# Second attention of a fused two-layer kernel: slot-innermost scores, division behind the sums, early expert chunks, routing by tanh

### Which function is being tuned?

```python
# layer 0: generated linear, attention, router, 8 experts (256 wide); then layer 1:
kx = modulated_linear(x, s, ...)            # 8 batches x 128 tokens x 128
kx = kx.reshape(B, N, 16, 8); q = k = v = kx
scores = einsum('bnhd,bnjd->bnhj', q, k) / sqrt(8)   # 16 x 16 inside each token
A = softmax(scores)
out = einsum('bnhj,bnjd->bnhd', A, v).reshape(B, N, 128)
out = modulated_linear(out, s, ...)          # style in, demodulation behind
# layer 1 experts: top 2 of 8 by softmax, weights divided by their sum
h = gelu(einsum('nc,ech->enh', xf, w1)); y = einsum('enh,ehc->enc', h, w2)   # 512 wide
out = einsum('ne,enc->nc', comb, y)
return x + attention_layer_0 + out
```

### Which lines change?

- Scores are stored head by head with the 16 slots innermost, so that maxima and sums read neighbouring elements. The symmetric copies follow that order.
- The exponentials are no longer divided. The inverse goes through ScalarE (spread to 128 columns), TensorE (transposed), ScalarE (read, times the style), and VectorE multiplies the summed slots by it (`normalised`).
- VectorE takes six slots and GpSimd ten; in the last pair ten and six. VectorE's slots have an exponential of their own, into PSUM.
- Keys are made in groups of 2, 2 and 4 batches, with the bias added last.
- The first products of the first three expert chunks, their gelus and low parts are issued among the last pair's sums, with the gelu table loaded ahead of them; the filling matmuls at the start of the second experts go.
- The second routing picks the two from the logits and takes their weights from tanh of half their gap.
- ScalarE reads layer 0's last combine row, and GpSimd makes its next two weight splits after layer 0's last addition.

The diff, cut to its core:

```diff
+KEY_BANK = (1, 3, 2, 2)
+VALUE_SLOTS = (6, 6, 6, 10)
-START_FILL = (1, 4)
+START_FILL = (1, 0)
+AHEAD = 3
# TensorE
+            def slot_sums(b):
                 if b >= 2:
                     pe.wait_ge(att_read, b - 1)
                 for n in range(H1):
                     if n == 0:
                         pe.wait_ge(prod_near, b + 1)
-                    elif n == NEAR:
+                    elif n == VALUE_SLOTS[b // 2]:
                         pe.wait_ge(prod_far, b + 1)
...
+            def inverse_spread(q):
+                pe.wait_ge(inv_spread, q + 1)
+                if 1 <= q < BATCH // 2 - 1:
+                    pe.wait_ge(inv_read, 2 * q)
+                for t in range(2):
+                    m = mm(INVERSE_AT(q, t), inv_wide[:, q % 2, t, :], C("ident"), is_transpose=True)
+                m.then_inc(inv_tr, 1)
+            for q in range(last):
+                inverse_spread(q)
+                if q >= 1:
+                    output(2 * q - 1)
+                slot_sums(2 * q)
+                if q >= 1:
+                    logits(1, 2 * q - 2)
+                    logits(1, 2 * q - 1)
+                slot_sums(2 * q + 1)
+                output(2 * q)
+            first_product(ahead)
+            slot_sums(2 * last)
+            output(2 * last - 1)
+            inverse_spread(last)
+            first_product(ahead + 1)
+            slot_sums(2 * last + 1)
+            output(2 * last)
+            first_product(ahead + 2)
+            output(2 * last + 1)
+            second_product(ahead)
+            for t in range(2 * last - 2, BATCH):
+                logits(1, t)
             experts(1)
# ScalarE
             def soft(q):
                 act.wait_ge(sub_done, q + 1)
-                activate(pair, pair, ACT.Exp, scale=float(D1) ** -0.5).then_inc(soft_exp, 1)
+                activate(near_soft(q, None), amat[:, q % 2, :, :, 0:VALUE_SLOTS[q]], ACT.Exp,
+                         scale=float(D1) ** -0.5).then_inc(soft_exp, 1)
+                act.wait_ge(soft_exp, q + 1)
+                activate(pair, pair, ACT.Exp, scale=float(D1) ** -0.5).then_inc(soft_all, 1)
+            for q in range(last):
+                inverse_wide(q)
+                inverse_read(q)
+                if q >= 1:
+                    block_output(2 * q - 1)
+                far_scores(q + 1)
+                soft(q + 1)
+                block_output(2 * q)
+            nc.scalar.preload_act_table_set("gelu_and_others")
+            gelus(ahead)
+            inverse_wide(last)
+            block_output(2 * last - 1)
+            inverse_read(last)
+            gelus(ahead + 1)
+            block_output(2 * last)
+            block_output(2 * last + 1)
# VectorE
+            def normalised(b):
+                dve.wait_ge(att_mm, b + 1)
+                dve.wait_ge(inv_read, b + 1)
+                if b >= 2:
+                    dve.wait_ge(mo_mm, BATCH + b - 1)
+                v.tensor_tensor(att_t[:, b % 2, :], bank[4 + b % 2][:, 0:128], inv_t[:, b // 2 % 2, b % 2, :],
+                                ALU.mult).then_inc(att_read, 1)
+            for q in range(last):
                 s = head_products(q + 1)
-                w = exponentials_sum(q)
+                if q >= 1:
+                    normalised(2 * q - 1)
+                inverse(q)
+                near_values(2 * q)
                 near_scores(q + 1, s)
-                w = inverse(q, w)
-                w = weights(q, w)
-                near_values(2 * q, w)
+                near_values(2 * q + 1)
+                normalised(2 * q)
                 s = maxima(q + 1)
-                near_values(2 * q + 1, w)
                 less_maximum(q + 1, s)
             split_output(1, 0)
-            routing(1)
+            near_values(2 * last)
+            normalised(2 * last - 1)
+            near_values(2 * last + 1)
+            inverse(last)
+            lower_part(ahead)
+            normalised(2 * last)
+            lower_part(ahead + 1)
+            normalised(2 * last + 1)
+            second_routing()
+            routed(1)
             experts(1)
# GpSimd
             layer_of_experts(0)
+            pool.wait_ge(x1_done, HALVES)
             split_weights(E + 1)
+            split_weights(E + 2)
             for b in range(BATCH):
-                pool.wait_ge(a_done, b // 2 + 1)
+                pool.wait_ge(soft_all, b // 2 + 1)
```

More of the change, by code:

```diff
@@ L202, in weight_slot, with OUT_BANK, INVERSE_AT @@
             return 512 * (k % 6) if k < E else 1024 * ((k - E + 1) % 3)
+        def OUT_BANK(b):
+            return 0 if b == BATCH - 1 else 6
+        def INVERSE_AT(q, t):
+            return bank[7 if q == BATCH // 2 - 1 else 1][:, SEQ * (t + 1):SEQ * (t + 2)]
         def by_gpsimd(j):
@@ L496, in experts @@
                 for c in range(first, end + LAG):
-                    if c < end:
+                    if c < end and (layer == 0 or c >= first + AHEAD):
                         first_product(c)
@@ L507, in experts @@
                         keep_warm(START_FILL[layer], bank[5])
-                    if c - LAG >= first:
+                    if c - LAG >= first + layer:
                         second_product(c - LAG)
@@ L515, in _ @@
             experts(0)
[L518 to L537, removed]
+            for at, count in ((0, 2), (2, 2), (4, 4)):
+                pe.wait_ge(x1_done, at // PER_HALF + 1)
+                pe.wait_ge(wmod_done, HALVES)
+                dst = bank[KEY_BANK[at // 2]]
+                for b in range(at, at + count):
+                    mm(dst[:, SEQ * (b - at):SEQ * (b - at + 1)], x1[:, SEQ * b:SEQ * (b + 1)], wmod[:, b, :],
+                       start=b == at, stop=False, skip_group_check=True)
+                mm(dst[:, 0:128 * count], C("ident"), view(C("kb"), 0, [[0, count], [1, 128]]),
+                   start=False, skip_group_check=True).then_inc(kx_mm, 1)
+            def slot_sums(b):
                 if b >= 2:
@@ L543, in _, with output @@
                         pe.wait_ge(prod_near, b + 1)
-                    elif n == NEAR:
+                    elif n == VALUE_SLOTS[b // 2]:
                         pe.wait_ge(prod_far, b + 1)
-                    m = mm(bank[3 + b % 2][:, 0:128], prod[:, b % 2, 128 * n:128 * (n + 1)], C("ident"),
+                    m = mm(bank[4 + b % 2][:, 0:128], prod[:, b % 2, 128 * n:128 * (n + 1)], C("ident"),
                            start=n == 0, stop=n == H1 - 1, is_transpose=True)
                 m.then_inc(att_mm, 1)
[L549 to L555, removed]
+            def inverse_spread(q):
[3 more added lines that the diff above has]
+                for t in range(2):
+                    m = mm(INVERSE_AT(q, t), inv_wide[:, q % 2, t, :], C("ident"),
+                           is_transpose=True)
+                m.then_inc(inv_tr, 1)
+            def output(b):
+                pe.wait_ge(att_read, b + 1)
+                if 1 <= b < BATCH - 1:
+                    pe.wait_ge(mo_done, BATCH + b)
+                mm(bank[OUT_BANK(b)][:, 0:SEQ], C("wo_t"), att_t[:, b % 2, :]).then_inc(mo_mm, 1)
+            last = BATCH // 2 - 1
+            ahead = FIRST_CHUNK[JOBS_PER_LAYER]
+            for q in range(last):
[20 more added lines that the diff above has]
+                logits(1, t)
             experts(1)
@@ new lines, in soft, with inverse_wide, inverse_read @@
+                activate(pair, pair, ACT.Exp, scale=float(D1) ** -0.5).then_inc(soft_all, 1)
+            def inverse_wide(q):
+                act.wait_ge(inv_made, q + 1)
+                if q >= 2:
+                    act.wait_ge(inv_tr, q - 1)
+                activate(inv_wide[:, q % 2, :, :].rearrange("p t (h d) -> p t h d", h=H1),
+                         view(inv[:, q % 2, :, :], 0, [[H1, 2], [1, H1], [0, D1]]), ACT.Copy).then_inc(inv_spread, 1)
+            def inverse_read(q):
+                act.wait_ge(inv_tr, q + 1)
+                if q >= 2:
+                    act.wait_ge(att_read, 2 * q - 2)
+                for t in range(2):
+                    activate(inv_t[:, q % 2, t, :], INVERSE_AT(q, t), ACT.Copy,
+                             scale=style[:, 1, 2 * q + t:2 * q + t + 1]).then_inc(inv_read, 1)
@@ L666, in experts, with gap_tanh @@
-            def experts(layer):
[L667 to L679, removed]
-                    if layer == 0 and c in WMOD_AFTER:
[L681 to L686, removed]
+            def gap_tanh():
+                act.wait_ge(rt_sub, 2)
+                activate(rs[:, 5, :, :], rs[:, 4, :, :], ACT.Tanh, scale=0.5).then_inc(rt_exp, 1)
@@ new lines, in gelus @@
+            def gelus(c):
+                j, fc = CHUNK_LIST[c]
+                layer, e, _ = JOBS[j]
+                act.wait_ge(h_mm, c + 1)
+                if c >= 3:
+                    act.wait_ge(y_mm, c - 2)
+                a = CONST_AT["b1"][0] + CHUNKS[0] * e + fc
+                bias = dict(bias=const[:, a:a + 1]) if layer == 0 else {}
+                h = bank[1 + c % 3][:]
```

(179 more changed lines are left out.)

66 lines of the change are left out of this document (33 added, 33 removed).

### What did one profiled run look like?

How to read it: one execution, slowest core, us unless ns; L and a number is a source line. 1 busy time by engine, 2 the same in 40 slices (tenths; PEclk the granted TensorE clock), 3 DMA queues, 4 the chain that set the end, 5 groups by cost and what they waited for, 6 DMA issues and landing times.

```text
span 314.1 us, 4352 instructions
## 1 busy us (share of the span) xinstructions
PE 254.9 (81%) x1513; PEld 192.2 (61%) x1513; DVE 230.4 (73%) x389; ACT 169.1 (54%) x335; POOL 97.5 (31%) x76
## 2 busy tenths in 40 slices
PE   6768589888689789999950348587989999999994
PEld 2355345555466458888720448585768888888882
DVE  4089666678632889877998999977676766767665
ACT  1036445533441948888614122227757777777771
POOL 5185000000000028474610422480054743753210
PEclk9556555555555999999995577799999999999999
DMA  7733000000000002210020000002002102000001
GB/s 172 239 98 103 3 0 3 2 0 2 2 0 0 2 1 67 68 48 21 0 67 0 3 1 0 0 2 67 0 0 70 37 31 67 2 0 0 3 0 68
DMA packets 3156, 9.80 MB, mean 31 GB/s; under 512 B 365, under 2 KB 365, under 8 KB 3069
## 3 DMA queue, kind: packets, MB, share of 16 engines
q1 hardware_dynamic: 3134, 9.52, 10.5%
HBM read 8.99 MB, written 0.52 MB: 30 GB/s over the span
## 4 chain that ended last, share of the span: by engine, by line
PE 59%; DVE 26%; ACT 5%; issue 5%; DMA 3%; POOL 2%; DVEq 0%; POOLq 0%; ACTq 0%
PE bank L250 58%; DVE negm L825 6%; DVE early L974 3%; DVE val L981 3%; DMA early<-in_cond_pack 3%; DVE bank L987 1%; DVE probs L1019 1%; DVE bank L1000 1%; DVE g_lo L936 1%; DVE x L930 1%; POOL w_lo L1068 1%; ACT L562 1%; ACT val L562 1%; DVE val L994 1%; POOL probs L1106 1%
## 5 line engine op out<-in xcount | busy, mean ns | idle before, releaser
L936 DVE TENSOR_TENSOR g_lo<-bank,g_hi 128x512 fp32r<-128x512 f32 x96 | 66.2, 691 | 31.3 <-ACT bank L562 29.8
L1078 POOL TENSOR_TENSOR x<-x,weighted 128x512 f32<-128x512 f32 x26 | 33.6, 1294 | 68.6 <-DVE weighted L923 54.4
L562 ACT ACTIVATE g_hi<-bank 128x512 fp32r<-128x512 f32 x64 | 38.3, 599 | 23.5 <-PE bank L250 23.5
L250 PE MATMUL bank<-g_hi,w_hi 128*128 128x512 f32 x96 | 38.2, 398 | 4.9 <-DVE g_lo L936 4.6
L250 PE MATMUL bank<-const,probs 128*128 128x128 f32 x128 | 21.4, 341 | 25.4 <-DVE probs L1019 25.4
L250 PE MATMUL bank<-mo_hi,w_hi 128*128 128x512 f32 x96 | 38.1, 397 | 0.4 <-DVE mo_lo L800 0.4
L562 ACT ACTIVATE bank<-bank 128x512 f32<-128x512 f32 x64 | 38.0, 594 | 0.0
L250 PE MATMUL bank<-mo_hi,w_lo 128*128 128x512 f32 x96 | 37.6, 392 | 0.0
L250 PE MATMUL bank<-g_hi,w_lo 128*128 128x512 f32 x96 | 37.4, 390 | 0.0
L250 PE MATMUL bank<-g_lo,w_hi 128*128 128x512 f32 x96 | 37.4, 390 | 0.0
L250 PE MATMUL bank<-mo_lo,w_hi 128*128 128x512 f32 x96 | 37.4, 390 | 0.0
(11 more groups left out here) (139 smaller groups left out, 454.4 us busy)
## 6 DMA issues: line engine op xcount, KB each, us to landing
raw<-in_w_layer SPq DMA_DIRECT2D x8, 512.0 KB, 3.7
raw<-in_w_layer SPq DMA_DIRECT2D x8, 256.0 KB, 2.8
early<-in_cond_pack SPq DMA_DIRECT2D x1, 1145.6 KB
xT<-in_x_t SPq DMA_DIRECT2D x1, 512.0 KB, 10.7
out_t<-x SPq DMA_DIRECT2D x2, 256.0 KB, 2.2
const<-in_const_pack SPq DMA_DIRECT2D x1, 469.0 KB, 11.1
projp<-in_proj_pack SPq DMA_DIRECT2D x1, 449.5 KB, 9.8
selp<-in_sel_pack SPq DMA_DIRECT2D x1, 64.0 KB, 11.1
```

Source lines behind the costliest of these rows:

```text
L250: return nc.tensor.matmul(dst, lhs, rhs, start=start, stop=stop, **kw)
L562: return nc.scalar.activation(dst, src, func, **kw)
L936: v.tensor_tensor(g_lo[:, c % 3, :], bank[1 + c % 3][:], g_hi[:, c % 3, :].bitcast(F32), ALU.subtract).then_inc(lo_done, 1)
L1078: p.tensor_tensor(x1[:, tokens], before[:, tokens], weighted[:, j % 2, :], ALU.add).then_inc(acc_done, 1)
```

### How fast was the old version?

| | us |
|---|---|
| median of three runs (lowest, highest) | 315.74 (312.83, 316.91) |
| the profiled execution, its span | 315.88, 314.1 |
| busy: PE, DVE, ACT, POOL | 254.9, 230.4, 169.1, 97.5 |
| POOL far value products, 896 elements, mean | 1.749 |
| DVE nine slots' value products, 1152 elements, mean | 1.355 |
| DVE subtraction of the maxima, 512 elements, mean | 0.681 |
| DVE near weights, 288 elements, mean | 0.455 |
| DVE read of a combine row, 512 elements, mean | 0.683 |
| DVE last addition of layer 0's second half, 160.44 us | 0.69 |
| ScalarE table load ahead of the second layer's gelus, 214.01 us | 1.28 |

### What was expected?

VectorE was taken to set the pace between the expert stages. Savings of 5.1 (turns), 2.8 (start) and 5.5 (end) made 13.4 us, with 2 kept back for new waits: 304.5 us predicted, range 300 to 309.5.

### Did it help?

Faster: a run takes 3.2% less time than it did.

Median 305.81 us of four runs (305.12 to 307.14) against 316.1 (312.83 to 316.91) for the kernel before: ratio 0.9676, 95% interval 0.964 to 0.9713. The profiled spans are 303.3 and 314.1 us.

A forecast was written before the change was run, and what follows sets the result against it.

The forecast's parts named there:

- VectorE sets the pace of the pair loop, 5.1 us over three turns: Pair loop between the expert stages: VectorE works back to back, 11.13 us a turn; net 1.7 us saved a turn, 5.1 over three.
- the forecast 0.2: VectorE's turn: two multiplications by the inverse go (0.79 us), two products of 128 elements are added, about 0.3 us each.
- GpSimd's ten slots stay beneath the turn: Pair loop: GpSimd's ten slots take about 2.5 us a block, 5 a pair, below a turn of 9.4.
- The start, 2.4 us and 0.4 for the first maxima: Before the loop: addition without GpSimd's split beside it, combine row off VectorE, two-block keys save 2.4 us; first maxima 0.4 more.
- The end, 14.8 to about 9 us, 5.5 gained: Last subtraction to first second product: 14.8 us becomes about 9, VectorE's 7.5 plus one pass through TensorE; saves 5.5.
- Expert products behind are bound by TensorE and keep their length: Expert products behind the attention: TensorE bounds them, so their length does not change.
- The 2 us kept back for new waits: Held back from the 13.4 us sum for new waits, above all the inverse's trip through ScalarE, TensorE and ScalarE before normalising.
- counter-case: Strongest way to the other side: eight normalisations each wait 2 us for the inverse, about 320 us; chance of slower 0.04.

### Why was the prediction right?

The change took 10.3 us off the median (316.1 to 305.81), 1.3 less than the 11.6 that 304.5 stood for, and the time fell inside the range of 300 to 309.5. The main cause: three serial stretches around the second attention shrank, the turns of VectorE by 4.8 us, the end from the last subtraction of maxima to the second layer's first second product by 5.5, of which 1.6 came back right behind, and the start by 2.1. Of the 5.5, 2.6 come from ScalarE's gelus no longer standing behind an exponential and a table load, and 2.0 from the early expert chunks; the other 0.9 is a last attention output that, without the early chunks, comes earlier than before, for a reason that no run isolates.

**VectorE sets the pace of the pair loop, 5.1 us over three turns.** Right in kind; measured 4.7 (11.1 us a turn before; 9.70, 9.52 and 9.47 after), and 4.8 with the first maxima. Strided reductions came down from 1.04 to 0.68 us; with the old layout alone put back, the stretch was 2.8 us longer and the median 307.8. With nine slots for VectorE alone it was 1.5 longer and the median 306.61, not the 2.4 of the products' pitch, since the shorter products had left VectorE up to 0.5 us of waiting for TensorE's sums. With the division alone put back ahead of the products it was 2.1 longer and the kernel took 308.46: 0.7 a turn and not the forecast 0.2. From reciprocal to value product 1.2 us passed instead of 0.3, but of the two normalisations that went only one gave back its 0.20; in the place of the other the maxima waited for ScalarE's copies. The three don't add up to 4.8, for each was undone beside the others.

**GpSimd's ten slots stay beneath the turn.** Right: two blocks took 5.2 us of 9.5.

**The start, 2.4 us and 0.4 for the first maxima.** Measured 2.1 and 0.1. The addition beside GpSimd's split had taken 2.35 us and takes 0.69 since the split waits; with that wait alone taken out the stretch grew by 2.6 us and the kernel took 308.22. Of the 2.6, 1.65 are the addition and 0.9 the key and bias matmuls behind it, which ran at a granted clock of 0.50 there. In that run, as in the kernel before, the addition began inside GpSimd's split and ended 0.54 us behind its end. The Trainium skill, page SBUF — State Buffer, section "SBUF: two separate sides", says that a VectorE operation with two SBUF inputs and a GpSimd operation that reads SBUF exclude one another on a shared port pair for a whole instruction; by that rule the addition does nothing until the split ends, and the trace agrees, with 0.54 us left of a 0.69 us operation. The first maxima gained little because ScalarE's copies ahead of them, now strided, took 1.00 us for both and not 0.8.

**The end, 14.8 to about 9 us, 5.5 gained.** The size was right (9.3), in part by luck. The prediction had seen the table load and the gelus in line before, but it priced the new stretch as 7.5 us of VectorE and one pass through TensorE. In the trace the chain held 5.1 us of VectorE, up to the last reciprocal, 0.4 of ScalarE and 3.8 of TensorE, with two chunks' first products between the sums. The last attention output came 10.0 us behind the last subtraction before and 10.1 after. What went is what followed it: in the old order ScalarE's first gelu stood behind the routing's exponential, which waited for the last logits and three steps of VectorE, and then behind a 1.28 us table load, so that it started 2.8 us behind that output. With the early chunks alone put behind the sums, the gelu started 0.24 us behind the output; the stretch was 2.0 longer than in the changed kernel and the kernel took 307.19, 1.4 us more. So freeing the gelus is worth 2.6 us and the early chunks 2.0, of which 0.7 only moved behind the first second product. The other 0.9 is the output itself, which then came 9.1 us behind the subtraction; what made it earlier is not shown. With an exponential of the logits ahead of the gelus besides, so that the table is loaded behind it, the kernel took 312.2, another 5.0, and the stretch grew by 5.1. About 2.6 of that is owed to first products and further logits ahead of the exponential and to slower sums, which the kernel before did not have; the other 2.5 confirm the 2.6. The Trainium skill, page ScalarE: Activation LUTs, section "Table sets: the hidden batching unit", lists exponential and gelu under different sets, so that a switch costs a load; the trace agrees, 1.28 us at each switch between them. Weights from tanh leave the order free: the tanh ran between two gelus in 0.21 us with no load.

**Where it missed: "Expert products behind are bound by TensorE and keep their length".** The stretch from the first second product to the first combine row grew from 11.0 to 12.6 us. Half of that is the last logits (0.8 us of TensorE), which moved behind the first second product. The other half is waiting: the routing's steps on VectorE now fall into this stretch, and TensorE waited for low parts that stand among them, so that it was no longer bound by TensorE alone. With the early chunks put behind the sums, where the logits come first again, the stretch took 11.9. The rest of the second layer kept its 85.8 us.

**The 2 us kept back for new waits, and the counter-case.** The counter-case let each of eight normalisations wait 2 us for the inverse, about 320 us in all (315.7 less 13.4 and 16 more is 318). The inverse's trip through ScalarE, TensorE and ScalarE was never waited for in the turns: it ended 2.8, 2.6 and 2.4 us ahead of its use in the first, second and third. Only once, in the last pair, did VectorE stand still for it, 0.9 us. So the 2 us went elsewhere: to the 1.6 of the stretch behind and to the starts and turns that fell a little short.

### What carries over to other kernels?

Look at what an engine's queue holds ahead of the first operation of the next stage: here one small exponential with its table load held the gelus back by 2.6 us, more than the 1.4 us that three chunks of work moved forward took off the kernel, and a function that ran beside the gelu without a load freed the order. Lay out a tensor by the operation that reduces it, since the engine that paces the loop paid 0.36 us for each strided reduction. When work goes to another engine, price it by the turn's next limit: of 2.4 us of slots moved away from VectorE, about a third came back as waiting for the sums.

### What did the runs show of the hardware that was not expected?

TensorE's granted clock fell by half after gaps of two to four microseconds. With GpSimd's splits started at once it had 1.00 ahead of a gap of 2.08 us and 0.50 in the 2.1 us behind it, and four key products took 1.22 us instead of 0.71; in the run with an exponential ahead of the gelus it stood still for 4.3 us and had 0.55 and 0.53 in the 3.7 us that followed. In the kernel before, the same wait for layer 0's addition held four bias matmuls (1.88 us from 156.79), and the eight key products that followed took 1.16 us at a granted clock of 1.00, the faster of the two levels.
